# Graph attention's first stage: other places for weight parts, normalising, bias product and bias rows

**Trace summary.** One profiled execution on the slowest core, in us unless ns is written; L12 is line 12 of the kernel. 1 busy time (PEld: TensorE's weight loads), 2 busy tenths in 40 slices (PEclk: granted clock), 3 DMA queues, 4 the chain that ended last, 5 costly groups with the idle time before them and its releaser, 6 DMA issues. The chain is left out here.

```text
span 808.3 us, 19871 instructions
## 1 busy us (share of the span) xinstructions
PE 655.8 (81%) x8112; PEld 475.1 (59%) x8112; DVE 572.3 (71%) x1240; ACT 475.9 (59%) x746; POOL 361.2 (45%) x344
## 2 busy tenths in 40 slices
PE   6997789999999786874689798979978954999463
PEld 2333367778777675544367698847777942455232
DVE  4897578767786575367679769359977747688587
ACT  4563567777786532783479652558846333366466
POOL 6498377667765440443659700038840001455100
PEclk9799599999999976996789799989999996599767
DMA  7454500000000000000000000000000003300000
GB/s 245 159 208 144 162 2 3 2 3 3 2 4 3 2 1 1 1 2 0 1 2 2 2 1 3 2 1 2 2 2 2 2 1 100 109 2 1 1 0 27
DMA packets 19770, 24.50 MB, mean 30 GB/s; under 512 B 4488, under 2 KB 15952, under 8 KB 19680
## 3 DMA queue, kind: packets, MB, share of 16 engines
q1 hardware_dynamic: 19248, 23.23, 8.9%
q10 hardware_dynamic: 432, 0.01, 0.0%
HBM read 20.54 MB, written 2.69 MB: 29 GB/s over the span
## 5 line engine op out<-in xcount | busy, mean ns | idle before, releaser
L678 POOL TENSOR_TENSOR probs_lo<-probs,probs_hi 128x768 f16<-128x768 f32 x64 | 105.0, 1643 | 60.6 <-ACT probs L872 55.4
L929 DVE TENSOR_REDUCE max_cols<-banks 128x2 f16<-128x768 f32 x64 | 61.5, 962 | 20.4 <-PE banks L759 20.2
L871 ACT ACTIVATE probs_hi<-banks 128x768 f16<-128x768 f32 x64 | 51.8, 810 | 25.5 <-PE banks L781 25.1
L872 ACT ACTIVATE probs<-banks 128x768 f32<-128x768 f32 x64 | 51.5, 805 | 0.0
L2566 ACT ACTIVATE n_probs<-banks 128x1024 f32<-128x1024 f32 x32 | 32.7, 1023 | 31.4 <-PE banks L2492 31.3
L2427 POOL TENSOR_TENSOR n_max_diag<-n_identity_h,n_max_cols 128x512 f16<-128x512 f16 x32 | 33.3, 1039 | 39.6 <-DVE n_max_cols L2628 32.8
L1711 POOL TENSOR_TENSOR g_diag_products<-g_probs,identity_two 128x512 f32<-128x512 f32 x32 | 40.7, 1271 | 21.1 <-ACT g_probs L2025 13.0
L2628 DVE TENSOR_REDUCE n_max_cols<-banks 128x2 f32<-128x512 f32 x64 | 41.0, 683 | 10.8 <-PE banks L2468 10.6
L1704 POOL TENSOR_TENSOR g_values_lo<-g_values,g_values_hi 128x512 f16<-128x512 f32 x16 | 18.0, 1124 | 68.1 <-DVE g_values L2139 68.1
L800 PE MATMUL banks<-values_hi,probs_hi 128*128 128x65 f16 x384 | 41.8, 194 | 6.7 <-DVE out_normal L946 3.8
L1820 PE MATMUL banks<-g_values_hi,g_probs_cols_hi 128*128 128x65 f16 (+1 forms) x384 | 41.8, 199 | 2.8 <-DVE g_probs_cols_lo L2150 2.2
(11 more groups left out here) (531 smaller groups left out, 2321.7 us busy)
## 6 DMA issues: line engine op xcount, KB each, us to landing
c_wide<-ssm_c_rows SPq DMA_DIRECT2D x8, 512.0 KB, 4.0
abs_z<-ssm_c_rows SPq DMA_DIRECT2D x4, 512.0 KB, 3.8
soft_tail<-ssm_c_rows SPq DMA_DIRECT2D x4, 512.0 KB, 3.8
w_all<-in_L_ffn_w_dram SPq DMA_DIRECT2D x2, 512.0 KB
narrow_parts<-nk_parts SPq DMA_DIRECT2D x6, 128.0 KB, 3.1
narrow_parts<-nq_parts SPq DMA_DIRECT2D x6, 128.0 KB, 2.4
nk_terms<-narrow_parts SPq DMA_DIRECT2D x2, 384.0 KB, 3.6
nq_terms<-narrow_parts SPq DMA_DIRECT2D x2, 384.0 KB, 4.4
```

What stands on the lines that cost most here:

```text
L678: nc.gpsimd.tensor_tensor(flat(e_lo[n % 3][:]), flat(e[n % 2][:]), flat(e_hi[n % 3][:]), ALU.subtract)\
L871: nc.scalar.activation(e_hi[n % 3][:], banks_of(("unit", n))[:, :, 0:KEYS], ACT.Exp, scale=DK ** -0.5)
L872: nc.scalar.activation(e[n % 2][:], banks_of(("unit", n))[:, :, 0:KEYS], ACT.Exp, scale=DK ** -0.5)\
L929: nc.vector.tensor_reduce(max_col[n % 2][:].rearrange("p (h n) -> p h n", h=2)[:, :, 0], row_banks[:, :, 0:KEYS], AX.X, ALU.max, negate=Tr ...
```

**Old kernel.**

| | before |
|---|---|
| time, median of 3 runs | 808.38 us (806.09 to 809.15) |
| the profiled execution's own time | 810.03 us |
| its span | 808.3 us |
| mean granted TensorE clock | 0.887 |
| busy: PE, DVE, ACT, POOL | 81%, 71%, 59%, 45% |
| 366 to 376 us: PE, DVE, ACT, POOL busy | 0.80, 7.03, 1.60, 0.33 us |
| 376 to 389 us: the same | 7.83, 11.58, 5.39, 10.80 us |
| 420 to 440 us: the same | 18.23, 19.43, 18.16, 19.25 us |

**Computes.**

```python
def _L1_attn_ref(x, gamma_in, Wq, Wk, Wv, gnn_w, gnn_b, lin_w, lin_b, Wo, gamma_out):
    xn = layer_norm(x, gamma_in)
    q, k, v = heads(xn @ Wq) * scale, heads(xn @ Wk), heads(xn @ Wv)      # 16 heads of 64
    attn = softmax(where(causal_mask, mask_value, q @ k.T))
    out = attn @ v
    adj = clip(attn + eye(n), 0, 1); deg = adj.sum(-1)
    feats = v
    for l in range(2):
        h = feats @ gnn_w[l] + gnn_b[l]
        feats = gelu(adj @ h / deg + feats)
    out = out + feats @ lin_w + lin_b
    return layer_norm(out @ Wo, gamma_out)
```

**Modification.** GpSimd first makes the masks and identities, then waits for VectorE's five normalised tiles, and only then makes the low weight parts. Of the eight tiles VectorE writes five and ScalarE three (`VECTOR_TILES = range(5)`, `SCALAR_TILES = range(5, TILES)`). On TensorE the bias product with `lin_bb` comes after the eight transposes instead of before them; ScalarE copies both `wo` products after its two high parts of the columns. The bias rows of the graph layers are made by GpSimd in the first chunk, ahead of its third diagonal product: four single rows of both layers into a zeroed tile, and from that two copies on all partitions. TensorE waits for them at the first graph product.

```diff
--- before.py
+++ after.py
@@ -1592,7 +1592,7 @@
         lin_bb = r.sb("lin_b_wide", [P, P])
         ones = r.sb("g_ones", [P, P], F16)
         b_parts = r.sb("g_bias_parts", [P, 2, 2, GK], F16)
-        b_low = r.sb("g_bias_low", [P, 2, GK])
+        b_picked = r.sb("g_bias_picked", [P, 2, GK], F16)
         bias = [r.sb(f"g_bias_rows{l}", [P, HALF, GK], F16) for l in range(2)]
         const_rows = r.sb("lin_b_wo_rows", [P, D])
         ident_b = r.sb("identity_b", [P, P], BF16)
@@ -1628,6 +1628,7 @@
 
         const_done, lin_psum, lin_ready, wide_ready, bias_ready = (r.sem(n) for n in (
             "const_done", "lin_psum", "lin_ready", "wide_ready", "bias_ready"))
+        xh_scalar, bias_picked = r.sem("xh_scalar"), r.sem("bias_picked")
         xh_ready, xt_psum, x_hi_ready, x_lo_ready, w_hi_ready, w_lo_ready, wq_lo_ready = (r.sem(n) for n in (
             "xh_ready", "xt_psum", "x_hi_ready", "x_lo_ready", "w_hi_ready", "w_lo_ready", "wq_lo_ready"))
         v_ones, v_psum, v_hi_ready, v_ready, v_lo_ready, diff_ready = (r.sem(n) for n in (
@@ -1668,12 +1669,19 @@
             steps = Tally(pool, end_steps)
             steps.add(nc.gpsimd.memset(mask[:], 0.0))
             steps.add(nc.gpsimd.memset(ident_b[:], 0.0))
-            steps.add(nc.gpsimd.memset(bias[0][:], 0.0))
-            steps.add(nc.gpsimd.memset(bias[1][:], 0.0))
+            steps.add(nc.gpsimd.memset(b_picked[:], 0.0))
             given.wait(pool)
             nc.gpsimd.tensor_copy(lin_bb[:], lin_b[:].broadcast_to([P, P])).then_inc(wide_ready, 1)
             nc.gpsimd.memset(ones[:], 1.0).then_inc(wide_ready, 1)
             steps.step(nc.gpsimd.memset(ident_two[:], 0.0))
+            nc.gpsimd.affine_select(out=mask[:], in_=mask[:], compare_op=ALU.is_ge, fill=MASKED, base=0,
+                                    pattern=[[0, 2], [-1, P]], channel_multiplier=1).then_inc(const_done, 1)
+            nc.gpsimd.affine_select(out=ident_b[:], in_=ident_b[:], compare_op=ALU.not_equal, fill=1.0, base=0,
+                                    pattern=[[-1, P]], channel_multiplier=1).then_inc(const_done, 1)
+            steps.step(nc.gpsimd.affine_select(out=ident_two[:], in_=ident_two[:], compare_op=ALU.not_equal, fill=1.0,
+                                               base=0, pattern=[[0, 2], [-1, P]], channel_multiplier=1))
+
+            pool.wait_ge(xh_ready, 5)
             pool.wait_ge(w_hi_ready, 2)
             nc.gpsimd.tensor_tensor(wqk_lo[:, 1, :], w_qk[:, 1, :], wqk_hi[:, 1, :], ALU.subtract)\
                 .then_inc(w_lo_ready, 1)
@@ -1681,21 +1689,19 @@
             nc.gpsimd.tensor_tensor(wv_lo[:], wv[:], wv_hi[:], ALU.subtract).then_inc(w_lo_ready, 1)
             nc.gpsimd.memset(v_hi[:, :, :, GK], 1.0).then_inc(v_ones, 1)
             nc.gpsimd.memset(v_lo[:, :, :, GK], 0.0).then_inc(v_ones, 1)
-            nc.gpsimd.affine_select(out=mask[:], in_=mask[:], compare_op=ALU.is_ge, fill=MASKED, base=0,
-                                    pattern=[[0, 2], [-1, P]], channel_multiplier=1).then_inc(const_done, 1)
-            nc.gpsimd.affine_select(out=ident_b[:], in_=ident_b[:], compare_op=ALU.not_equal, fill=1.0, base=0,
-                                    pattern=[[-1, P]], channel_multiplier=1).then_inc(const_done, 1)
-            steps.step(nc.gpsimd.affine_select(out=ident_two[:], in_=ident_two[:], compare_op=ALU.not_equal, fill=1.0,
-                                               base=0, pattern=[[0, 2], [-1, P]], channel_multiplier=1))
-
-            steps.step(nc.gpsimd.tensor_copy(b_parts[:, :, 0, :], b_g[:]))
-            steps.step(nc.gpsimd.tensor_tensor(b_parts[:, :, 1, :], b_g[:], b_parts[:, :, 0, :], ALU.subtract))
-            for l in range(2):
+
+            def layer_biases():
+
+
+                steps.step(nc.gpsimd.tensor_copy(b_parts[:, :, 0, :], b_g[:]))
+                steps.step(nc.gpsimd.tensor_tensor(b_parts[:, :, 1, :], b_g[:], b_parts[:, :, 0, :], ALU.subtract))
                 for i in range(4):
                     row = slice(32 * i, 32 * i + 1)
-                    nc.gpsimd.tensor_copy(bias[l][row], b_parts[row, l, i % 2, :].unsqueeze(1)
-                                          .broadcast_to([1, HALF, GK])).then_inc(bias_ready, 1)
-            pool.wait_ge(bias_ready, 8)
+                    nc.gpsimd.tensor_copy(b_picked[row], b_parts[row, :, i % 2, :]).then_inc(bias_picked, 1)
+                pool.wait_ge(bias_picked, 4)
+                for l in range(2):
+                    nc.gpsimd.tensor_copy(bias[l][:], b_picked[:, l, :].unsqueeze(1).broadcast_to([P, HALF, GK]))\
+                        .then_inc(bias_ready, 1)
 
             def values_low(ch, n):
                 t, half = v_group(n)
@@ -1728,6 +1734,8 @@
                 values_low(ch, 1)
                 for u in range(GU + 2):
                     n = GU * ch + u
+                    if n == 2:
+                        layer_biases()
                     if u < GU:
                         diagonal(n)
                     if u >= 2:
@@ -1849,6 +1857,8 @@
 
             def graph_product(ch, k, l, i):
                 pe.wait_ge(cols_ready, 16 * ch + k + 1)
+                if ch == 0 and i == 0:
+                    pe.wait_ge(bias_ready, 2)
                 fill_ring(ch, i)
                 fill_ring(ch, i + 1)
                 for h in range(2):
@@ -1969,14 +1979,23 @@
 
             given.wait(pe)
             for c in range(GPAIRS):
-                nc.tensor.matmul(bank[c // 4][:, (c % 4) * D:(c % 4 + 1) * D], lin_t[:], wo[:, c, :], start=True,
-                                 stop=True)
+                ins = nc.tensor.matmul(bank[c // 4][:, (c % 4) * D:(c % 4 + 1) * D], lin_t[:], wo[:, c, :], start=True,
+                                       stop=True)
+            ins.then_inc(lin_psum, 1)
+            for t in range(TILES):
+                if t in (3, 4):
+                    pe.wait_ge(xh_ready, t + 1)
+                elif t < 3:
+                    pe.wait_ge(xh_ready, 4)
+                else:
+                    pe.wait_ge(xh_scalar, t - 4)
+                ins = nc.tensor.transpose(bank[4 + t // 4][:, (t % 4) * P:(t % 4 + 1) * P], xh[:, t, :], g.ident[:])
+                if t % 4 == 3:
+                    ins.then_inc(xt_psum, 1)
             pe.wait_ge(wide_ready, 2)
             for c in range(GPAIRS):
                 ins = nc.tensor.matmul(bank[2][:, 0:D], lin_bb[:], wo[:, c, :], start=(c == 0), stop=(c == GPAIRS - 1))
             ins.then_inc(lin_psum, 1)
-            pe.wait_ge(xh_ready, 1)
-            transpose_rows(nc, pe, xh, None, g.ident[:], bank[4:6], xt_psum)
             pe.wait_ge(x_lo_ready, 2)
             pe.wait_ge(wq_lo_ready, 1)
             pe.wait_ge(w_lo_ready, 1)
@@ -1987,7 +2006,6 @@
             pe.wait_ge(lin_ready, 2)
             pe.wait_ge(const_done, 2)
             pe.wait_ge(v_ones, 2)
-            pe.wait_ge(bias_ready, 8)
             chunk(0)
             chunk(1)
 
@@ -1995,16 +2013,21 @@
         def _(act):
             given.wait(act)
             nc.scalar.activation(wqk_hi[:, 0, :], w_qk[:, 0, :], ACT.Copy, scale=GK ** -0.5).then_inc(w_hi_ready, 1)
+            nc.scalar.copy(wqk_hi[:, 1, :], w_qk[:, 1, :]).then_inc(w_hi_ready, 1)
             norm_root(nc, act, nb, 1)
-            nc.scalar.copy(wqk_hi[:, 1, :], w_qk[:, 1, :]).then_inc(w_hi_ready, 1)
             nc.scalar.copy(wv_hi[:], wv[:]).then_inc(w_hi_ready, 1)
-            act.wait_ge(lin_psum, 1)
-            nc.scalar.copy(halves(lin_wo[:].rearrange("p c n -> p (c n)")), two_banks[0]).then_inc(lin_ready, 1)
-            nc.scalar.copy(const_rows[:], bank[2][:, 0:D]).then_inc(lin_ready, 1)
+            act.wait_ge(nb.scale_ready, 1)
+            for t in SCALAR_TILES:
+                nc.scalar.activation(xh[:, t, :], g.x[:, t, :], ACT.Identity, bias=nb.shift[:, t:t + 1],
+                                     scale=nb.rstd[:, t:t + 1]).then_inc(xh_scalar, 1)
             for j in range(2):
                 act.wait_ge(xt_psum, j + 1)
                 nc.scalar.activation(x_hi[:, j * BANK:(j + 1) * BANK], bank[4 + j], ACT.Copy, scale=gamma_in[:, 0:1])\
                     .then_inc(x_hi_ready, 1)
+            act.wait_ge(lin_psum, 1)
+            nc.scalar.copy(halves(lin_wo[:].rearrange("p c n -> p (c n)")), two_banks[0]).then_inc(lin_ready, 1)
+            act.wait_ge(lin_psum, 2)
+            nc.scalar.copy(const_rows[:], bank[2][:, 0:D]).then_inc(lin_ready, 1)
 
             def split_projections(n):
                 act.wait_ge(qk_psum, n + 1)
@@ -2113,8 +2136,10 @@
             ends = Tally(dve, end_steps_v)
             norm_stats(nc, ends, nb, g.x)
             norm_scale(nc, dve, ends, nb, 1)
-            norm_apply(nc, ends, nb, g.x, xh)
-            nc.vector.memset(diag[:], 0.0).then_inc(xh_ready, 1)
+            for t in VECTOR_TILES:
+                nc.vector.tensor_scalar(xh[:, t, :], g.x[:, t, :], nb.rstd[:, t:t + 1], nb.shift[:, t:t + 1], ALU.mult,
```

(2 more changed lines are left out.)

**Effect.** The edit saved 0.69% of the run time.

| | before | changed |
|---|---|---|
| time, median of 7 runs each, side by side | 806.09 us (803.61 to 809.15) | 800.71 us (799.55 to 803.28) |
| ratio | | 0.9931, 95% interval 0.9905 to 0.9957 (5.6 us less, 3.5 to 7.7) |
| span of the profiled execution | 808.3 us | 798.3 us |
| mean granted TensorE clock in it | 0.887 | 0.893 |
| first projection, counted from GpSimd's first instruction of the stage | 13.33 us | 7.93 us |

The two profiled spans differ by 10.0 us, more than the medians do. The next two fences show where the graph attention ends: the statistics of its last norm, from the view by tile (nanoseconds minimum/median/maximum, then first and last start). First the kernel before, then the changed one.

What follows compares the result with a forecast made beforehand. It took the second graph attention's start as bound by normalised rows, VectorE seeming to wait for GpSimd. Start 3.9 less 0.5, plus clock 1.2, made 4.6 us saved: 803.8 us, range 801.0 to 806.8.

Steps and rivals of the forecast that it cites:

- GpSimd's weight difference holds VectorE's tiles up: Second layer's graph attention, normalised rows: one tile took 2759 ns, median 382, beside GpSimd's 2.24 us difference; VectorE seems to wait.
- The projections start 3.4 to 3.9 us earlier: Second layer's graph attention: transposes start five microseconds earlier, projections at about 385.1 instead of 389.00; 3.9 us, less 0.5.
- The bias product, moved behind the transposes, ends last before the projections: TensorE before the projections: transposes from 380.5, then 1.97 us and the bias product's 2.61 us, give projections at about 385.1.
- The projections at the full clock give one to two microseconds: TensorE products ahead of the first scores: nearly 4 us long at clock 0.51, they lose one to two microseconds; 1.2 counted.
- The bias rows move into idle time of GpSimd, so they cost next to nothing: GpSimd before the third diagonal product, idle 4.02 us: rows take four to five microseconds, little excess reaches other engines.
- The forecast slowdown: GpSimd's differences delay VectorE's weight difference by 2.24 us or more, bias rows delay diagonals 3 us: about 811 us; slower 0.06.

**Why the prediction was right in direction and too small.**

Times into the stage are counted from GpSimd's first instruction in it. The first diagonal product is GpSimd's first work on a softmax result and serves here as the end of the stage's start.

The main cause of the gain is two parts of the change together: GpSimd's two weight differences (the low parts of the key and then of the value weights) no longer run while VectorE normalises, and the bias rows no longer stand in front of the first scores. These two parts alone, put into the kernel before, gave a ratio of 0.9929 (0.9901 to 0.9957), and the whole change gave 0.9931 (0.9905 to 0.9957). The bias rows have to move: with GpSimd's wait alone the ratio was 1.0045, and with the whole change but the bias rows left early 1.0059, both slower than the kernel before. GpSimd's wait carries about half: the whole change without it kept 0.9964 (0.9936 to 0.9992). No run had the later bias rows alone.

- **GpSimd's weight difference holds VectorE's tiles up.** Right. With the wait taken out of the changed kernel, one of five tiles took 2826 ns where the median in the changed kernel is 337, and a tiny operation on 8 elements a partition 1.91 us where it takes 0.17; that operation ended within 0.04 us of GpSimd's difference. The Trainium skill, page "SBUF — State Buffer", section "SBUF: two separate sides", says that VectorE, in a two-port mode or with two SBUF inputs, and GpSimd share a pair of ports, that the first to start keeps it for its whole instruction, and that the other blocks; the trace agrees, with 1.91 us and 2.12 us for the two records. For the long tile the records do not settle which was first: it starts at 381.11 us and GpSimd's second difference at 381.13. The prediction read the kernel before not quite rightly: its 2759 ns tile ran beside the second difference, the value part (381.76 to 383.87 us), and a tile of 2159 ns beside the first, so two tiles were held and not one. Both differences were moved, so the forecast did not suffer. The two tiles by themselves:

```profile
L161 DVE TENSOR_SCALAR xh_rows<-x_rows,graph_norm_rstd,graph_norm_shift x1: 2159/2159/2159, 379.7 to 379.7; 128x128 f32<-128x128 f32 x1
L161 DVE TENSOR_SCALAR xh_rows<-x_rows,graph_norm_rstd,graph_norm_shift x1: 2759/2759/2759, 381.8 to 381.8; 128x128 f32<-128x128 f32 x1
```

- **The projections start 3.4 to 3.9 us earlier.** This is the step that failed: too small. They came 5.40 us earlier (7.93 us into the stage and not 13.33). The mis-sized terms are the transposes and the bias product, which the prediction took at the lengths that they had in the kernel before, 1.97 and 2.61 us, with 0.5 us more for a lower clock. There the transposes ran at a granted clock of 0.50, behind 3.60 us of idling, and the bias product at 0.74 on average. In the changed kernel TensorE idled 0.66 us before the transposes, both ran at 1.00, and they took 1.09 and 1.95 us: 1.5 us less together. The transposes also started 0.4 us earlier than forecast.
- **The bias product, moved behind the transposes, ends last before the projections.** Wrong. It ended at 382.47 us and GpSimd's key difference at 382.93; GpSimd released the first projection, and its value difference the first value rows. With the bias product put back in front of the transposes of the changed kernel, the first diagonal product came at 17.15 us instead of 17.14: there the place of the product is worth nothing. ScalarE's three tiles are worth 0.77 us at that point, because GpSimd may start that much sooner.
- **The projections at the full clock give one to two microseconds.** Right in size. The granted clock of that stretch was 1.00 after 0.51, and the way from the first projection to the first diagonal product shrank from 10.89 to 9.21 us, 1.7 us. The reason given, that the bias product fills the idle time before the projections, was not needed: with the product back in front, TensorE idled 1.79 us before the projections, and they were granted 1.00 too. In the kernel before, the clock was at 0.50 already in the transposes, behind the 3.60 us of idling that the change removes.
- **The bias rows move into idle time of GpSimd, so they cost next to nothing.** Right for their new place (3.4 us, with 0.53 us of waiting left), but the prediction asked only what they would cost there and not what they had held up. In the kernel before their record ended 0.26 us ahead of the first scores, which wait for them, and that gap is there too when TensorE visibly waits for them. Without their move the start's gain is lost in a 5.9 us wait on TensorE. That the change moved them as well was luck for the forecast: it had no term for this wait.
- **The forecast slowdown**, GpSimd's differences holding VectorE's own weight difference: it went the other way. VectorE's took 1.16 us (1.23 before) and GpSimd's 2.99 instead of the 2.12 it takes undisturbed.

In sum the prediction had 4.6 us, 3.4 for the start and 1.2 for the clock. In the traces, one execution of each kernel, the first diagonal product came 7.1 us earlier (5.4 and 1.7) and the attention lost 7.0 us; the medians differ by 5.4 us. The forecast of 803.8 us, 801.0 to 806.8, lies 3.1 us above the 800.71 us measured for two reasons: 0.8 us because the gain was larger, and 2.3 us because the kernel before, run beside it, had a median of 806.09 us and not the 808.38 the forecast started from.

**What to carry to other kernels.**

Before costing a shortened chain, look for everything else that the same consumer waits for and when it ends; a wait that ends just as the work would have begun anyway is invisible in the idle times and can take the whole gain (here a ratio of 1.0059 and not 0.9931). Keep GpSimd's large two-input operations out of stretches where VectorE writes short tiles from and to SBUF on the critical path. Do not carry TensorE's durations from behind a long idle time into a plan that removes the idle time.

**What was not expected of the hardware.**

- A record's length includes the time that the operation is held: 1.91 us instead of 0.17 for 8 elements a partition on VectorE. On GpSimd the key difference took 2.99 to 3.00 us in the six kernels where it started beside VectorE's operation with two SBUF inputs (1.16 to 1.23 us), and 2.12 us in the changed kernel without GpSimd's wait, where VectorE's operation was the one held. That the longer record, too, holds a wait is likely and not shown.
- Not every VectorE operation is held. In the changed kernel without GpSimd's wait, GpSimd's difference started at 377.73 us, before the last of the eight aggregations of the statistics (377.79). That one took 149 ns as its neighbours did, and all eight 0.65 us (0.64 in the changed kernel), while the scalar operation behind them was held until GpSimd had ended.
- On GpSimd, a copy of 512 float16 values on one partition took 0.66 us (5.26 / 8), and the same copy on all 128 partitions 0.58 us (1.16 / 2). So one wide copy a layer stands for four narrow ones.
